# Decoder layer on one core: row- and column-tiled attention matmuls, folded norms, routing weights applied after the down product

### What is the reference?

```python
def layernorm(x): return (x - mean(x)) / sqrt(var(x) + 1e-5)      # over the last axis

def attn(x, Wqkv, bqkv, Wo, bo):          # 16 heads of 8; the sequence of 64 is folded into the heads by reshape
    qkv = (x @ Wqkv.T + bqkv).reshape(B, 16, S, 24)
    q, k, v = split(qkv, 3, axis=-1)
    p = softmax(einsum('bhsd,bhtd->bhst', q, k) / sqrt(8))
    return einsum('bhst,bhtd->bhsd', p, v).reshape(B, S, D) @ Wo.T + bo

def xattn(q, c, wq, wk, wv, wo):          # autocorrelation along the sequence
    Q, K, V = (q @ wq, c @ wk, c @ wv)    # as heads of 8
    corr = irfft(rfft(Q) * conj(rfft(K)))
    top, idx = top_k(corr, 4)             # weights softmax(top)
    # out[t] = sum_i w[i] * V[(t - idx[i]) % 8], then @ wo
    
def ffn(x, gate_w, w_up, w_down, bias):   # 8 experts, hidden 256, two chosen per token
    scores = sigmoid(x @ gate_w.T)
    sel = top_k(scores + bias, 2)
    # w_e = score of e where chosen, else 0
    return sum_e(square(relu((x * w_e) @ w_up[e].T)) @ w_down[e].T)

x = x + attn(layernorm(x)); x = x + xattn(layernorm(x), ctx); x = x + ffn(layernorm(x))
```

### What was edited?

- Scores: one step per chunk instead of four. The quad is the innermost loop, so neighbouring matmuls read different 32-row groups and write different PSUM banks, four at a time. pv: the quad is innermost as well, so neighbours write different 32-column groups. corr: contracts 64 rows at a time into two banks, half the columns each.
- Norms: x is transposed unnormalised. Centring is folded into the weights (new products wc and wu with a centring matrix); the factor 1/sigma is applied behind the product (qkv), on ScalarE (xs) or inside the gate's exp and in the squared routing weight.
- Scores are copied to SBUF by ScalarE (sev), VectorE takes the maximum there (smax), GpSimd subtracts (psub), TensorE flips, and ScalarE's exp empties the flipped bank.
- V shares the transposes of Q and K, and vtr is one step instead of two.
- Experts: ScalarE does relu out of PSUM and square; the down product has hidden as the stationary and the down weights as the moving operand, so tokens are rows; VectorE multiplies by the squared weight and adds into the residual (mac, two per expert and chunk). wt, wb, acc and fin are gone, and so is the transposing step g (w8 is transposed on VectorE).
- Every engine has a written order of its own, each PE step with its PSUM banks, all eight in use.

```diff
+PE_ORDER = """
+xt.0.0@0 wc.0.0@1 qkv.0.0@2 qkv.0.1@3 xt.1.0@4 wc.1.0@5 cdft.0.0@6 qkv.1.0@7 qkv.1.1@0 xt.2.0@1 cdft.1.0@2 qkv.2.0@4
+score.0.0@5,3,6,1 qkv.2.1@2 vtr.0.0@7 wu.0.0@0 xt.3.0@5 cproj.0.0@3 cproj.1.0@6 flip.0.0@1 qkv.3.0@7 flip.0.1@5 vtr.1.0@3
...
+up.3.6@7 up.3.7@2 down.3.0@0 down.3.1@1 down.3.2@5 down.3.3@4 down.3.4@6 down.3.5@3 down.3.6@0 down.3.7@7
+"""
...
+                if name == "psub":
+                    pool.wait_ge(done["smax"], NTH[("smax", a, part)])
+                    pool.wait_ge(done["sev"], NTH[("sev", a, part)])
+                    both = praw[:, part].rearrange("p (h s) -> p h s", s=S)
+                    nc.gpsimd.tensor_tensor(both, both, negm[:, a, part, :].unsqueeze(2).broadcast_to([P, GROUPS, S]),
+                                            ALU.add).then_inc(done["psub"], 1)
...
+                if name == "sev":
...
+                    nc.scalar.copy(praw[:, part], psum("score", a, 0, part)).then_inc(done["sev"], 1)
                 if name == "exp":
...
+                    nc.scalar.activation(prob[:, a % 2, part], psum("flip", a, part).rearrange("p (i n) -> p i n", n=P),
+                                         ACT.Exp, scale=SCALE).then_inc(done["exp"], 1)
...
+                    nc.scalar.activation(rel[:, u % 3, :], psum("up", a, part), ACT.Relu).then_inc(done["rel"], 1)
...
+                        nc.vector.scalar_tensor_tensor(
+                            x12[:, 2 * a + t, :], psum("down", a, e)[:, D * t:D * (t + 1)], w2[:, a, t, e:e + 1],
+                            x12[:, 2 * a + t, :], ALU.mult, ALU.add).then_inc(done["mac"], 1)
...
                 if name == "score":
...
                     for h in range(GROUPS):
                         for g in range(2):
-                            cols = slice(S * g, S * (g + 1))
-                            last = mm(s_ps[cols, S * h:S * (h + 1)], feat[q:q + HD, 0, a % 2, g, h, :],
-                                      feat[q:q + HD, 1, a % 2, g, h, :], start=True, stop=True)
-                    last.then_inc(score_full, 1)
+                            for r in range(QUAD):
+                                rows_r = slice(32 * r, 32 * r + HD)
+                                last = mm(psum(name, a, 0, r)[S * g:S * (g + 1), S * h:S * (h + 1)], feat[rows_r, a % 2, g, 0, h, :],
+                                          feat[rows_r, a % 2, g, 1, h, :], start=True, stop=True)
+                    last.then_inc(full[name], 1)
...
+                    for t in range(2):
+                        for i in range(PAIRS):
+                            for r in range(QUAD):
                                 last = mm(o_ps[32 * r:32 * r + 32, S * (PAIRS * t + i):S * (PAIRS * t + i + 1)],
...
+                    for t in range(2):
+                        for half in range(2):
+                            last = mm(y_ps[:, D * t:D * (t + 1)], hid[:, u % 3, 2 * P * half + P * t:2 * P * half + P * (t + 1)],
+                                      wdn_sb[:, e, half, :], start=(half == 0), stop=(half == 1))
```

More of the change, by code:

```diff
@@ L43 @@
 SCALE = float(HD) ** -0.5
-HIGH = 0xFFFFF000
-W_K, W_V, W_O2, W_Q, W_O, W_GATE = 0, 128, 256, 384, 512, 640
+V0 = 2 * D
+W_K, W_V, W_O2, W_O = 0, 128, 256, 384
+W_LEN = 512
+A_QKV, A_Q, A_GATE = 0, 384, 512
+A_LEN = A_GATE + EXPERTS
 R_BQKV, R_BO, R_EBIAS, R_LEN = 0, 384, 512, 520
-C_ID = 0
-C_ODD = 128
-C_POW = C_ODD + 2
+C_ID, C_CEN, C_POW = 0, 128, 256
 C_FWD = C_POW + 2
 C_INV = C_FWD + D
[L56 to L125, removed]
@@ L128 @@
[L128 to L141, removed]
+C_REL = C_INV + 3 * 2 * L
+C_IOTA = C_REL + 8
+C_HEAD = C_IOTA + 8
+C_LEN = C_HEAD + D
+PE_ORDER = """
+xt.0.0@0 wc.0.0@1 qkv.0.0@2 qkv.0.1@3 xt.1.0@4 wc.1.0@5 cdft.0.0@6 qkv.1.0@7 qkv.1.1@0 xt.2.0@1 cdft.1.0@2 qkv.2.0@4
@@ new lines @@
+score.0.0@5,3,6,1 qkv.2.1@2 vtr.0.0@7 wu.0.0@0 xt.3.0@5 cproj.0.0@3 cproj.1.0@6 flip.0.0@1 qkv.3.0@7 flip.0.1@5 vtr.1.0@3
+qkv.3.1@6 flip.0.2@1 score.1.0@4,5,2,3 flip.0.3@1 cdft.2.0@4 pv.0.0@1 vtr.2.0@5 cdft.3.0@7 flip.1.0@2 cproj.2.0@3 flip.1.1@4
+vt2.0.0@1 cproj.3.0@5 flip.1.2@7 wo.0.0@2 score.2.0@3,0,4,1 flip.1.3@6 wu.0.1@5 wu.0.2@7 pv.1.0@2 score.3.0@3,0,6,4 dft.0.0@1
+flip.2.0@2 qp.0.0@1 vt2.1.0@2 flip.2.1@3 wu.0.3@5 corr.0.0@2,1 wo.1.0@3 flip.2.2@7 flip.2.3@0 vtr.3.0@7 flip.3.0@1 pv.2.0@2
@@ new lines, with steps @@
+rs2.2.0 gs.0.0 rs3.1.0 xlo.1.0 gs.1.0 mix.2.0 rs2.3.0 rs3.2.0 xlo.2.0 gs.2.0 mix.3.0 rs3.3.0 xlo.3.0 gs.3.0
+"""
+SP_ORDER = """
+sto.0.0 sto.1.0 sto.2.0 sto.3.0
+"""
+def steps(text):
+    found = []
+    for word in text.split():
+        step, _, banks = word.partition("@")
+        name, a, part = step.split(".")
+        found.append((name, int(a), int(part), tuple(int(b) for b in banks.split(",") if b)))
+    return found
+ON_PE, ON_DVE, ON_ACT, ON_POOL, ON_SP = (steps(x) for x in (PE_ORDER, DVE_ORDER, ACT_ORDER, POOL_ORDER, SP_ORDER))
@@ new lines, with places @@
+SIGNALS = {"mac": 2}
+def places():
+    nth, of = {}, {}
+    for order in (ON_PE, ON_DVE, ON_ACT, ON_POOL, ON_SP):
+        for name, a, part, _ in order:
+            of[name] = nth[(name, a, part)] = of.get(name, 0) + SIGNALS.get(name, 1)
+    return nth
+NTH = places()
+BY_POOL = {(a, part) for name, a, part, _ in ON_POOL if name == "psub"}
+EMPTIES = {"wc": "wce", "wu": "wlo", "xt": "xte", "qkv": "nat", "cdft": "cde", "cproj": "cpe", "flip": "exp", "vtr": "vk",
+           "pv": "pvt", "vt2": "vte", "wo": "x1", "dft": "dfe", "qp": "prod", "corr": "top", "ov": "ove", "y2": "x2",
+           "xt3": "x3e", "gate": "eg", "up": "rel", "down": "mac"}
@@ L142, in decoder_layer, with emptied_by @@
+def emptied_by(name, a, part, place):
+    if name == "score":
+        return ("sev" if (a, place) in BY_POOL else "ssub", a, place)
+    return (EMPTIES[name], a, part)
+def decoder_layer(nc, x, ctxt, w_cen, w_mid, w_up, w_down, rows, consts, out):
     with ExitStack() as ctx:
@@ L247, in decoder_layer @@
[L247 to L259, removed]
@@ L260, in decoder_layer @@
-        ex_ready = sem("ex_ready")
-        tk = sem("tk")
[L262 to L273, removed]
+        ld_x = [sem(f"ld_x{a}") for a in range(CHUNKS)]
@@ new lines, in decoder_layer @@
+        ld_id, ld_qkv, ld_row, ld_wa, ld_con, ld_mid, ld_c, ld_dn = (
+            sem(n) for n in ("ld_id", "ld_qkv", "ld_row", "ld_wa", "ld_con", "ld_mid", "ld_c", "ld_dn"))
+        ld_up = [sem(f"ld_up{i}") for i in range(2)]
+        zeroed, ones_set = sem("zeroed"), sem("ones_set")
+        xb_ready = sem("xb_ready")
+        agg, veps, rstd_got = sem("agg"), sem("veps"), sem("rstd_got")
+        tk = sem("tk")
+        best_got = sem("best_got")
+        top_got = sem("top_got")
+        prod_got = sem("prod_got")
@@ L274, in decoder_layer @@
+        natqk, vals_part = sem("natqk"), sem("vals_part")
+        x3_raw = sem("x3_raw")
+        mixed = sem("mixed")
+        scaled = sem("scaled")
         stored = sem("stored")
+        full = {n: sem(n + "_full") for n in dict.fromkeys(s[0] for s in ON_PE)}
+        done = {n: sem(n + "_done") for n in dict.fromkeys(s[0] for s in ON_DVE + ON_ACT + ON_POOL)}
         ident = con[:, C_ID:C_ID + P]
+        fwd = con[:, C_FWD:C_FWD + 2 * 2 * NF].rearrange("p (i f) -> p i f", i=2)
+        bank_of = {s[0:3]: s[3] for s in ON_PE}
@@ L318, in _ @@
-            norms = 0
-            for name, a, part in STEPS:
-                if name in ("st1", "st2", "st3"):
-                    rsqrt(norms)
-                    norms += 1
-                if name == "score" and a == 0 and part == 0:
+            norms = {}
+            for name, a, part, _ in ON_POOL:
+                if name == "zero":
+                    nc.gpsimd.memset(nat[:], 0.0).then_inc(zeroed, 1)
+                    nc.gpsimd.memset(vkey[:], 0.0).then_inc(zeroed, 1)
+                    pool.wait_ge(zeroed, 2)
+                    for half in range(2):
+                        at = slice(64 * half, 64 * half + 64)
+                        last = nc.gpsimd.memset(vkey[at, :, :, :, :, 2 * HD + half:2 * HD + half + 1], 1.0)
+                    last.then_inc(done["zero"], 1)
+                    pool.wait_ge(done["zero"], 1)
+                if name == "xb":
@@ L349, in _ @@
-                if name == "corr":
-                    pool.wait_ge(w8_ready, a + 1)
-                    if a >= 2:
-                        pool.wait_ge(turn_full, turn_at[("g", a - 2, 0)] + 1)
-                    for b in range(NB):
-                        nc.gpsimd.tensor_tensor(
-                            mix[:, a % 2, b], w8[:, a, b, :].unsqueeze(1).broadcast_to([P, J, 8]),
-                            con[:, C_HEAD:C_HEAD + J].unsqueeze(2).broadcast_to([P, J, 8]), ALU.mult).then_inc(mix_ready, 1)
+                                            ALU.add).then_inc(done["xb"], 1)
@@ new lines, in _ @@
+                if name == "psub":
[4 more added lines that the diff above has]
+                                            ALU.add).then_inc(done["psub"], 1)
+                if name == "mix":
```

(161 more changed lines are left out.)

765 lines of the change are left out of this document (339 added, 426 removed).

### Where does the old version spend its time?

How to read it: one execution, slowest core, us unless ns; L and a number is a source line. 1 busy time by engine, 2 the same in 40 slices (tenths; PEclk the granted TensorE clock), 3 DMA queues, 4 the chain that set the end, 5 groups by cost and what they waited for, 6 DMA issues and landing times.

```text
span 171.5 us, 3956 instructions
## 1 busy us (share of the span) xinstructions
PE 153.6 (90%) x1504; PEld 128.2 (75%) x1504; DVE 117.5 (68%) x376; ACT 72.5 (42%) x153; POOL 37.8 (22%) x68
## 2 busy tenths in 40 slices
PE   0439999999989987889997999999999999999992
PEld 0209777987978975478985799777998788978981
DVE  1197549676199699999989857684789856736340
ACT  2001422545544133544274960545506447347250
POOL 7126111020952201601420240005024120200000
PEclk9999999955799999999999999999999999999999
DMA  5996000000000000000000000000000010011001
GB/s 120 315 381 248 4 0 0 4 0 2 4 0 4 0 4 2 0 6 0 4 0 0 4 2 4 0 2 0 4 0 0 0 31 6 2 31 34 0 0 31
DMA packets 4391, 5.34 MB, mean 31 GB/s; under 512 B 380, under 2 KB 3708, under 8 KB 4116
## 3 DMA queue, kind: packets, MB, share of 16 engines
q1 hardware_dynamic: 3796, 3.95, 6.8%
q10 hardware_dynamic: 576, 1.14, 2.3%
HBM read 4.56 MB, written 0.52 MB: 30 GB/s over the span
## 4 chain that ended last, share of the span: by engine, by line
PE 70%; DVE 19%; issue 4%; POOL 3%; ACT 2%; DMA 2%; DVEq 0%; POOLq 0%
PE ps L877 13%; PE ps L866 12%; PE ps L740 10%; PE ps L768 8%; PE ps L748 3%; PE ps L709 3%; PE ps L851 3%; DVE xn L480 2%; PE ps L756 2%; DVE negm L535 2%; DMA x_sb<-x 2%; PE ps L806 2%; PE ps L703 1%; DVE rel L659 1%; PE ps L729 1%
## 5 line engine op out<-in xcount | busy, mean ns | idle before, releaser
L877 PE MATMUL ps<-hid,wdn_sb 128*128 128x256 f32 x128 | 32.0, 385 | 0.0
L659 DVE SCALAR_TENSOR_TENSOR rel<-ps,wb_sb 128x512 f32<-128x512 f32 x32 | 21.9, 689 | 10.3 <-PE ps L866 4.5
L740 PEld LDWEIGHTS ps<-feat 8*64 8x64 f32 x512 | 20.4, 165 | 7.1 <-DVE feat L521 4.2
L740 PE MATMUL ps<-feat 8*64 8x64 f32 x512 | 22.7, 255 | 3.0 <-DVE feat L521 3.0
L877 PEld LDWEIGHTS ps<-hid,wdn_sb 128*128 128x128 f32 x128 | 22.6, 190 | 3.6 <-issue 0.6
L452 ACT ACTIVATE hid<-rel 128x512 f32<-128x512 f32 x32 | 19.8, 630 | 10.1 <-PE ps L877 6.6
L866 PE MATMUL ps<-xhi,whi 128*128 128x256 f32 x64 | 20.9, 327 | 0.2 <-DVE praw L537 0.2
L866 PE MATMUL ps<-xlo,whi 128*128 128x256 f32 x64 | 17.9, 279 | 0.0
L866 PE MATMUL ps<-xhi,wlo 128*128 128x256 f32 x64 | 17.8, 279 | 0.0
L389 ACT ACTIVATE praw<-praw 128x512 f32<-128x512 f32 x16 | 10.1, 634 | 17.4 <-DVE praw L537 17.3
L535 DVE TENSOR_REDUCE negm<-ps 128x8 f32<-128x512 f32 x16 | 11.0, 686 | 9.5 <-PE ps L740 9.5
(11 more groups left out here) (112 smaller groups left out, 252.1 us busy)
## 6 DMA issues: line engine op xcount, KB each, us to landing
wup_sb<-w_up SPq DMA_DIRECT2D x1, 1024.0 KB, 11.3
wdn_sb<-w_down SPq DMA_DIRECT2D x1, 1024.0 KB, 10.1
c_sb<-ctxt SPq DMA_DIRECT2D x1, 512.0 KB, 8.7
out<-x_sb SPq DMA_DIRECT2D x4, 128.0 KB, 1.8
con<-consts ACTq DMA_DIRECT2D x1, 464.0 KB, 6.2
x_sb<-x SPq DMA_DIRECT2D x1, 384.0 KB, 9.5
wmid_sb<-w_mid ACTq DMA_DIRECT2D x1, 324.0 KB, 7.2
row_sb<-rows ACTq DMA_DIRECT2D x1, 260.0 KB, 4.9
```

The source lines that it names most:

```text
L659: nc.vector.scalar_tensor_tensor(rel[:, a % 2, :].rearrange("p (c t) -> p c t", c=2), psum(name, a).rearrange("p (c t) -> p c t", c=2), 0. ...
L740: last = mm(s_ps[cols, S * h:S * (h + 1)], feat[q:q + HD, 0, a % 2, g, h, :], feat[q:q + HD, 1, a % 2, g, h, :], start=True, stop=True)
L877: last = mm(acc_ps[:, 0:2 * P], wdn_sb[:, e, half, :], hid[:, a % 3, 2 * P * half:2 * P * (half + 1)], start=(e == 0 and half == 0), stop= ...
```

### What were the times without the change?

| item | value |
|---|---|
| median of 3 runs | 168.37 us |
| span of the profiled execution | 171.5 us |
| busy: PE, PEld, DVE, ACT, POOL | 153.6, 128.2, 117.5, 72.5, 37.8 us |
| chain that ended last: PE, DVE | 70%, 19% of the span |
| DVE busy from 60 to 80 us, from 100 to 110 us | 18.7 of 20 us, 7.7 of 10 us |
| granted TensorE clock, 30 to 50 us | 0.74 (1.00 in the stretches beside it) |
| first PE transposes wait for the norm on DVE (L703) | 6.0 us |
| PE busy on weight spreading: wt L844, wb L851 | 1.1, 5.7 us |
| PE busy on mix L813, fin L884, vtr L756, corr L806 | 3.1, 1.7, 5.1, 5.9 us |
| DVE busy on norm application (L480, two groups), value transposes L528 | 4.9 and 3.3, 5.5 us |

### Did it help?

Run time went down by 23.6%.

The changed kernel takes 128.59 us (median of 4 runs, 127.98 to 129.28) against 169.96 us for the kernel before (168.25 to 173.48). Two of its four runs took 168.25 and 168.37 us, and to these the ratio is 0.764 (95% interval 0.756 to 0.773); its profile comes from an execution of 171.5 us, some 5 us longer than theirs.

The account below looks back on a forecast made before the run. The prediction took TensorE to bound the kernel, with VectorE holding another 19% of the chain. From 168.4 us it took 22 us for TensorE and 6 us for VectorE, about 140 us; it predicted 141 us, range 133 to 152.

Parts of the forecast that it names:

- 22 of 28 us: TensorE and VectorE savings: 22 us less on TensorE and 6 us on the chain from VectorE's shrinking stretches.
- the size of the tiled loops: Scores and pv on TensorE: side-by-side row or column groups save 3.7 us a chunk, 15 us in all.
- The limit by issue: Tiled scores and pv on TensorE: issue limits them to about 2.3 us and 1.4 us a chunk.
- what is taken away: TensorE: routing-weight spreading, mix and final transposes, half of vtr and corr; about 14 us less busy, some 12 on chain.
- The terms that the forecast names: VectorE: loses relu (21.9 us), subtraction (11.1), norm application, value transposes; gains 19 us of products; over 30 us less.
- its relief: VectorE's stretches on the chain should shrink, counted as 6 us.
- The feared way to no gain: GpSimd's subtraction at 1.47 us a quad bare on the chain (24 us), tiled matmuls overlapping no better (15 lost): near 178 us.
- TensorE bounds it: Whole kernel: TensorE is busy 153.6 of 171.5 us and holds 70% of the chain of waits.

### Why the forecast had the side right and the size too small

**Main cause.** TensorE is busy for 41 us less (153.6 to 112.8 us; the profiled span went from 171.5 to 126.3), and the other engines keep up with it. The largest part that runs separate is the order of the loops in scores and values: with only these loops put back the changed kernel took 146.0 instead of 128.6 us, 17.4 us more, of which the loops' own products are 16 us of busy time and stretches at the lower rate most of the rest. Next is the place of the subtraction: on VectorE instead of GpSimd it costs 6.9 us. Both put back: 152.7 us. So 24 of some 41 us are accounted for by runs, and they add. The remaining 16 to 17 us, from 152.7 to between 168.3 and 170 us, belong to the routing weights applied after the down product, the folded norms, the shorter value path and the orders; they were not separated.

**Right with all parts together: the gain is TensorE's own.** The forecast gave TensorE 22 of 28 us. Measured, busy time accounts for 40.8 of 45.2 us of span, idle time for 4.4.

**Wrong: the size of the tiled loops.** The step that failed said: limited by issue, scores go from 4.3 to about 2.3 us a chunk and values from 3.1 to 1.4 us, 15 us in all. They went to 1.52 and 1.03 us. At full rate that is 4 x (4.32 - 1.52 + 3.11 - 1.03), 19.5 us, so 4.5 us more than forecast. The limit by issue was an assumption with no row behind it. Not all of it is the order of the loops: with the four quads of scores in one step and the old order of the loops a chunk took 3.36 us, so the order alone is 3.36 to 1.52 us, 2.2 times; for the values, whose loops ran column group after column group, it is 3.0 times. The Trainium skill, page "TensorEngine Tiling (Array Packing)", section "Theoretical Speedup", gives up to 4 times for a small dimension of 32 or less; the trace agrees, with 2.2 and 3.0 times.

**Wrong: the rate at which the old kernel ran.** The forecast took 1.08 us a quad for all sixteen. In the chain of the kernel before the quads of the early stretch took 1.90 us, and the four transposes of a flip 0.85 us until 31 us and 0.44 us later. By busy time, scores and values fell by 25.4 us, 10.4 more than forecast, of which 4.5 are the step above and about 6 this rate. The flips (12.6 to 10.3 us), the first projections (9.6 to 7.8 us) and the context's transforms (12.9 to 10.0 us), which do the same work in both kernels, fell by another 7.0 us. So some 13 of the 41 us are the same work at a higher rate, and the forecast had put this at nothing. The changed kernel reaches the full rate at about 12 us; with only the loops put back it still did at 14 us (two context transposes 0.43 us before and 0.22 us after), so the early rise belongs to the parts that were not separated. The column of the granted clock shows only the second slow stretch (0.50 at 36 to 44 us), as the trace has no record of the clock before the rise at 31 us; durations of the same instruction at two places show both. The Trainium skill, page "TensorE: Matmul & The Clock Gate", section "Part 1: The HAM clock gate (the "warmup" mystery)", says that the array starts at half clock; the trace agrees, with 0.85 against 0.44 us.

**Wrong by addition: what is taken away.** The forecast put the spreading of the routing weights, the mix and final transposes and half of the value transposes and of the correlation at about 14 us of busy time. The rows it read add to 17 (1.1 + 5.7 + 3.1 + 1.7, half of 5.1, half of 5.9), and 16.3 were measured. The products that centre the weights cost 6.0 us of busy time (3.9, 1.6 and 0.5) where 4 was forecast.

Together these steps are 18 us of busy time that the 22 us did not hold (10.4 + 7.0 + 2.3 - 2.0), against 18.8 by the engine's total; times of groups overlap, so this is an estimate. The time missed by 12.4 us; some 5 us of the difference lie in the rows of the kernel before, which come from an execution that much longer than the 168.4 us that the forecast started from.

**Right in kind, not shown in size: VectorE.** The terms that the forecast names come to 28 us less (21.9 + 11.1 + 4.9 + 3.3 + 5.5 - 19), not over 30; VectorE's busy time fell by 31.1. On the path its relief was counted as 6 us; the subtraction alone measured 6.9 us, and all of its reliefs together were not measured. The 64 weighted sums after the down product took 19.1 us where 19 was forecast, ScalarE ended at 76.6 (forecast near 80), the last up and down at 5.69 and 7.16 us.

**The feared way to no gain.** GpSimd's subtraction was priced at 1.47 us and took 1.06, and GpSimd has no share of the chain that ended last. Moving it to VectorE made the kernel slower, so it stood on the better engine.

**What the forecast did not see, though it did not cost it the side.** "TensorE bounds it" does not mean that less work for TensorE is less time. In the kernel before, with the tiled loops put in and the four score steps of a chunk drawn together in its common order, the time was 173.2 against 171.5 us: TensorE's busy time fell by 15.7 us and its idle time rose by 15.3. Whether the tiled loops would have earned something with another order of that kernel was tried only in part: the subtraction's path and an earlier place for the norms, added singly, gave 172.8 and 171.5 us, and both together 168.1 us. Which part of the rest of the change lets the kernel keep what the loops save, own orders, folded norms or late routing weights, stays open.

### What carries over to other kernels?

Price a stage by durations at more than one place of the trace before summing: an unchanged instruction that takes twice as long early on says that the engine ran at half rate, also where the clock column reads 1.00 for want of a record. Many small products should alternate between row or column groups of the array, but look first at what stands behind them: here the same loops were worth 17.4 us in a kernel whose other engines kept up and nothing in one where TensorE then waited, mostly for VectorE. When an edit takes busy time away, compare idle time too; 15.7 us less of one and 15.3 us more of the other is no gain.

### What did the runs show of the hardware?

TensorE's clock fell once while the engine had not been idle. In the changed kernel with the old order of the loops, 64 score products on 8 rows each ran for 3.4 us from 16.8 us on, and the granted clock then fell to its lower level (window, length, PE busy, granted clock, DMA share, GB/s):

```profile
12.00:16.00 4.00, 4.00 (x22) 1.00 0.83 339
16.00:20.50 4.50, 4.50 (x133) 1.00 0.02 4
20.50:21.50 1.00, 1.00 (x4) 0.58 0.00 0
21.50:24.00 2.50, 2.50 (x8) 0.50 0.00 0
24.00:26.00 2.00, 2.00 (x15) 0.98 0.00 0
```

The changed kernel runs the same products in 1.5 us at that place and keeps 1.00 until 43 us. The Trainium skill, page "TensorE: Matmul & The Clock Gate", section "Part 1: The HAM clock gate (the "warmup" mystery)", ties the lower clock to idle time; this trace does not agree, as here it came with the engine busy for 4.5 of 4.5 us, and for the 4 us before. Why it fell was not tried.

Float32 products of 64 moving columns followed one another at 1.52 us / 64, about 24 ns, with four row groups and two column halves in turn, and at 1.03 us / 32, about 32 ns, with four column groups in turn.

GpSimd took 1,056 ns for a 128x512 sum in place with a broadcast operand, and, in the kernel before, 1,471 ns for a 128x512 difference of two full operands with an fp32r result.
